# A drawn group's masks in smaller portions over six steps, and a longer TensorE warm-up in two places

**Profile.** One profiled execution on the slowest core, in us unless ns is written; L12 is line 12 of the kernel. 1 busy time (PEld: TensorE's weight loads), 2 busy tenths in 40 slices (PEclk: granted clock), 3 DMA queues, 4 the chain that ended last, 5 costly groups with the idle time before them and its releaser, 6 DMA issues.

```text
span 1002.6 us, 26156 instructions
## 1 busy us (share of the span) xinstructions
PE 889.7 (89%) x8897; PEld 716.7 (71%) x8897; DVE 732.5 (73%) x2599; ACT 258.1 (26%) x757; POOL 728.2 (73%) x746
## 2 busy tenths in 40 slices
PE   6789797989997989979898999879999989998896
PEld 4567585768776777858676887767887868776675
DVE  5776867686875778675878687686868886866765
ACT  3221321222231313231222222222212231222214
POOL 3777777776777777777777677777777777777760
PEclk9879999979999999998999999998999999999998
DMA  7332332322232323232232243232323223222221
GB/s 172 78 78 68 75 77 70 85 63 72 62 78 67 84 67 81 68 76 68 75 84 69 73 118 81 68 79 67 74 65 82 70 76 81 59 75 67 69 53 37
DMA packets 118443, 75.43 MB, mean 75 GB/s; under 512 B 78165, under 2 KB 105941, under 8 KB 118309
## 3 DMA queue, kind: packets, MB, share of 16 engines
q0 software_dynamic: 23488, 48.15, 18.3%
q1 hardware_dynamic: 91333, 24.26, 10.6%
q10 hardware_dynamic: 3488, 1.31, 0.5%
HBM read 69.97 MB, written 2.44 MB: 72 GB/s over the span
## 4 chain that ended last, share of the span: by engine, by line
PE 59%; POOL 12%; DVE 12%; issue 10%; DMA 4%; DVEq 1%; ACT 1%; POOLq 0%; SPq 0%
PE ps L979 15%; PE ps L897 14%; POOL xg L601 12%; PE ps L912 11%; PE ps L919 6%; PE ps L885 6%; PE ps L963 4%; DVE oh_key L1242 3%; PE ps L893 3%; DVE A L1215 2%; DMA xg<-xt_table,idx 2%; DVE msg L1198 1%; ACT fin_sq L730 1%; PE ps L861 1%; DMA w1n_sb<-W1n_two 1%
## 5 line engine op out<-in xcount | busy, mean ns | idle before, releaser
L601 POOL DMA_INDIRECT xg<-xt_table,idx x734 | 722.1, 984 | 243.6 <-issue 208.7
L712 ACT ACTIVATE hT<-ps,cols 128x256 f32<-128x256 f32 x202 | 95.6, 473 | 636.0 <-PE ps L885 631.9
L1242 DVE TENSOR_SCALAR oh_key<-iota_k,keyf 128x500 bf16<-128x500 f16 x808 | 245.5, 365 | 1.2 <-ACT keyf L696 1.2
L897 PE MATMUL ps<-w2e_bd,hT 128*128 128x128 f32 x1616 | 243.9, 296 | 0.0
L897 PEld LDWEIGHTS ps<-w2e_bd,hT 128*128 128x128 f32 x1616 | 204.3, 199 | 26.0 <-issue 2.0
L912 PE MATMUL ps<-oh_key,xg 128*128 128x500 bf16 x736 | 190.7, 382 | 1.0 <-DVE A L1257 1.0
L1257 DVE TENSOR_TENSOR A<-ps,A 128x500 f32 x202 | 136.2, 674 | 69.3 <-PE ps L912 67.1
L979 PE MATMUL ps<-A 128*128 128x192 bf16 x1800 | 169.1, 254 | 8.3 <-DVE A L1215 8.2
L979 PEld LDWEIGHTS ps<-A 128*128 128x128 bf16 x1800 | 155.8, 101 | 26.1 <-DVE A L1215 15.0
L919 PEld LDWEIGHTS ps<-oh_rel,msg 128*65 128x65 f32 x1616 | 126.6, 145 | 20.7 <-DVE msg L1198 20.5
L919 PE MATMUL ps<-oh_rel,msg 128*65 128x20 f32 x1616 | 126.3, 214 | 16.9 <-DVE msg L1198 16.8
(11 more groups left out here) (109 smaller groups left out, 411.8 us busy)
## 6 DMA issues: line engine op xcount, KB each, us to landing
ea<-ea_t SPq DMA_DIRECT2D x202, 64.0 KB
xg<-xt_table,idx POOLq DMA_INDIRECT x734
A<-src_rows SPq DMA_DIRECT2D x18, 256.0 KB
idx<-src_cols SPq DMA_DIRECT2D x202, 2.0 KB
xt_table<-ident_h ACTq DMA_DIRECT2D x1, 800.0 KB, 11.0
xt_table<-xt_sb SPq DMA_DIRECT2D x6, 128.0 KB, 2.0
A<-A SPq DMA_DIRECT2D x2, 384.0 KB
out<-acc SPq DMA_DIRECT2D x5, 128.0 KB
```

The lines of the kernel that those rows point to most:

```text
L601: nc.gpsimd.indirect_dma_start(out=rows[:, j, k, :], out_offset=None, in_=table[:, :], in_offset=bass.IndirectOffsetOnAxis(ap=index[:, j, ...
L712: nc.scalar.activation(hT[:, s, 0, :, :], z, ACT.Relu, bias=b1e_up[:, 0:1], scale=1.0 - SLOPE)
L897: mm = nc.tensor.matmul(ps_e[sl][:, a * P:(a + 1) * P], hT[:, sl, part, a, :], w2e_bd[:, :], start=False, stop=(a == 1 and part == 1))
L1242: nc.vector.tensor_scalar(oh_key[:, sl, k, :], iota_k[:, 0:KEYS], kf[:, KEY, k:k + 1], None, ALU.is_equal)
```

**Timings so far.**

- time, median of 3 (lowest to highest): 1012.96 us (1007.5 to 1013.18)
- the profiled execution's own time: 1004.45 us
- its span in the profile: 1002.6 us
- TensorE busy: 889.7 us (89%)
- VectorE busy: 732.5 us (73%)
- GpSimd busy: 728.2 us (73%)
- ScalarE busy: 258.1 us (26%)
- mean granted TensorE clock: 0.956
- chain of waits that ended last: PE 59%, POOL 12%, DVE 12%, issue 10%, DMA 4%

**Task.**

```python
x_t = leaky_relu(x @ W1n + b1n) @ W2n + b2n          # node MLP
e_t = leaky_relu(edge_attr @ W1e + b1e) @ W2e + b2e  # edge MLP
agg = segment_sum(x_t[src] * e_t * dp_scale, dst)
x1  = layernorm(x + layernorm(x + agg * res_w) * gamma + beta)
msum = segment_sum(x1[src], dst); deg = segment_sum(1, dst)
out = layernorm(x1 + concat([x1, msum / max(deg, 1)]) @ W.T + b)
```

**Patch.** The 25 masks of a drawn group are made in six steps and not five: five in the first, four in each other, and in each step part of them ahead of the sums' addition, part between it and the counts' addition, part behind that. They begin 11 steps before the group and not 9, the list of drawn groups moves by one (15, 25, ... 185), the low bits of the indices get a buffer of their own, and a wait of the DMA queue on the group before goes. TensorE's warm-up products go from 4 to 8 before the first layer of the table, and 4 more stand between its second and third chunk.

```diff
-WARM = 4
+WARM = 8
+KEEP = 4
...
-    DRAWN = list(range(14, 187, 10))
+    DRAWN = list(range(15, 187, 10))
...
-    MASKS_EACH = 5
+    LEAD = 11
+    MASK_PLAN = [(2, 2, 1)] + [(2, 1, 1)] * 5
...
-    MOVED = [g - 9 > NEAR[FREE[0] - 1][0] for g in DRAWN]
-    ROOMY = [g - 10 > NEAR[FREE[1] - 1][0] for g in DRAWN]
+    MOVED = [g - LEAD > NEAR[FREE[0] - 1][0] for g in DRAWN]
+    ROOMY = [g - LEAD > NEAR[FREE[1] - 1][0] for g in DRAWN]
...
         drawn_lof = cols[:, 11:11 + TILES]
+        drawn_lo = drawn_lof.bitcast(I32)
...
-                    for n in drawn_at(g + 10):
+                    for n in drawn_at(g + LEAD + 1):
 
                         wait_from(sp, node_found, n)
-                        wait_from(sp, hot_done, n)
...
-            for _ in range(WARM):
-                nc.tensor.matmul(ps[:, 7, 0:2 * P], ones[:, 0:P], ones[:, 0:2 * P], start=True, stop=True)
+            def warm(count):
+                for _ in range(count):
+                    nc.tensor.matmul(ps[:, 7, 0:2 * P], ones[:, 0:P], ones[:, 0:2 * P], start=True, stop=True)
+
+            warm(WARM)
...
             node_hidden(0)
             node_hidden(1)
+            warm(KEEP)
             pe.wait_ge(second_loaded, 16)
...
+            def masks_at(g, part):
+
+                for m, counts in enumerate(MASK_PLAN):
+                    for n in drawn_at(g + LEAD - m):
+                        first = sum(sum(x) for x in MASK_PLAN[:m]) + sum(counts[:part])
+                        masks(n, first, first + counts[part])
...
                     add_sums(g, sl, base)
+                    if isinstance(g, int):
+                        masks_at(g, 1)
                     add_counts(g, base)
+                    if isinstance(g, int):
+                        masks_at(g, 2)
...
-                        for n in drawn_at(g + 9):
+                        for n in drawn_at(g + LEAD):
                             find_nodes(n)
-                        for m in range(MASKS_EACH):
-                            for n in drawn_at(g + 9 - m):
-                                masks(n, m * MASKS_EACH, (m + 1) * MASKS_EACH)
+                        masks_at(g, 0)
```

More of the change, by code:

```diff
@@ L81, in gnn_kernel @@
     LAST_JOB = {g: NEAR.index((g - 5 + TILES - 1, -1, g, TILES - 1, 0, 0)) for g in DRAWN}
-    MASKS_EACH = 5
+    LEAD = 11
+    MASK_PLAN = [(2, 2, 1)] + [(2, 1, 1)] * 5
+    assert sum(sum(x) for x in MASK_PLAN) == BLKS
     XB, XC, XR = 8, (AC - PARTS * D, AC - 2 * PARTS * D), AC - 2 * PARTS * D
@@ L113, in gnn_kernel @@
     for g in DRAWN:
-        busy |= set(range(g - 10, g + 1))
+        busy |= set(range(g - LEAD - 1, g + 1))
     UNROLLED = {g // RING for g in busy}
@@ L213, in gnn_kernel @@
         fixed_home = (A[:, 0:TILES, XG0:AC].bitcast(F32), A[:, 0:TILES, XG0 + 2 * D:AC], A[:, 0:EARLY_BLKS, XR:XG0].bitcast(I32),
-                      A[:, 0, XR:XR + 2 * TILES].bitcast(I32), A[:, TILES:TILES + 2, XG0:AC].bitcast(I16))
+                      A[:, TILES:TILES + 2, XG0:AC].bitcast(I16))
         FB = FREE_BLKS[0]
         roomy_home = (A[:, FB:FB + TILES, 0:4 * D].bitcast(F32), A[:, FB:FB + TILES, 2 * D:4 * D],
-                      A[:, FB:FB + TILES, 4 * D:8 * D].bitcast(I32), A[:, FB, 8 * D:8 * D + 2 * TILES].bitcast(I32),
-                      A[:, FB + 1:FB + 3, 8 * D:12 * D].bitcast(I16))
+                      A[:, FB:FB + TILES, 4 * D:8 * D].bitcast(I32), A[:, FB + 1:FB + 3, 8 * D:12 * D].bitcast(I16))
         drawn_lof = cols[:, 11:11 + TILES]
+        drawn_lo = drawn_lof.bitcast(I32)
         part_col = cols[:, 15:16]
@@ L380, in drawn_src, with node_of @@
             return home(n)[2]
-        def drawn_lo(n):
+        def node_of(n):
             return home(n)[3]
-        def node_of(n):
-            return home(n)[4]
         def drawn_at(g):
@@ L1222, in find_low @@
                 dve.wait_ge(idx_landed[g % RING], 16 * (g // RING) + 16)
-                nc.vector.tensor_scalar(drawn_lo(n), idx[:, g % RING, :], P - 1, None, ALU.bitwise_and).then_inc(low_found, 1)
+                nc.vector.tensor_scalar(drawn_lo, idx[:, g % RING, :], P - 1, None, ALU.bitwise_and).then_inc(low_found, 1)
                 dve.wait_ge(low_found, n + 1)
-                link(nc.vector.tensor_copy(drawn_lof, drawn_lo(n)))
+                link(nc.vector.tensor_copy(drawn_lof, drawn_lo))
             def low_hots(n):
```

**Effect.** Run time went down by 1.2%.

| | before | after |
|---|---|---|
| time, median of 4 (lowest to highest), us | 1013.07 (1007.5 to 1014.58) | 996.66 (994.19 to 997.51) |
| the profiled execution's own time, us | 1004.45 | 997.04 |
| its span, us | 1002.6 | 995.2 |
| GpSimd's gathers, busy us, mean ns | 722.1, 984 | 707.9, 964 |
| gathers longer than 1.2 us (counted in the timelines) | 24 | 8 |

The ratio is 0.988, with a 95% interval of 0.9839 to 0.9921: faster by 1.2%, clear of the measurement's uncertainty, and the time lies outside the range of 1003 to 1018 us. Ratios and intervals here are taken over executions in the chip's faster state and differ by up to 0.4% from the quotients of the printed medians, 0.984 for this pair. The two profiled executions differ by 7.4 us and the medians by 16.4, because the profiled one of before was a quick one (1004.45 us against a median of 1013.07).

What follows compares the result with a forecast made beforehand. GpSimd's 734 gathers were taken to bound the kernel (942 us, plus 21.5 us start and about 38 us tail: 1002 us). Fewer gather waits, -3 us, and the warm-up, +2 us, gave -1 us: forecast 1011 us, range 1003 to 1018 us.

Steps and rivals of the forecast that it cites:

- GpSimd's gathers set the pace at a fixed 984 ns: Loop over 202 groups: 734 gathers, each busy 984 ns after about 0.30 us of issue, 942 us together.
- their 4 us of waits: Group loop: gathers' waits for TensorE's counts and VectorE's messages, 20.0 us in 53 places, less 0.30 us each.
- the sum that left a gain of over 1% a chance of 0.12: Whole kernel: gathers 942 us, start 21.5 us and tail about 38 us, 1002 us; faster by over 1%: chance 0.12.
- TensorE's waits cost time only where a gather waits for a buffer: Group loop: TensorE, with 59% of the chain of waits, costs time only where gathers wait for free buffers, about 4 us.
- the masks' rows fill waits behind the sums and counts and take TensorE's waits away: Mask steps: at most three masks before the sums, not five; most TensorE waits on VectorE go, -3 us at the end.
- the warm-up moves the first gather by +2 us: Kernel start: added warm-up products, less 1.5 us from a faster clock, delay the first gather and the end by 2 us.
- The strongest way to slower: Added warm-up products run slow, 2.9 + 3.8 us, and masks delay counts 0.3 us in some 20 of 108 steps: 1025 us.
- what the gathers wait, 3 us: Mask steps: of TensorE's removed waits only what the gathers waited reaches the end, -3 us.
- 942 us of gathers, 21.5 us of start and about 38 us of tail: Whole kernel: 734 x 1.284 us of gathers, table in HBM at 21.5 us, tail after the last: 1002 against 1002.6 us.

**Why the prediction was wrong.**

**The main cause of the gain.** Masks no longer stand in a row of five ahead of the two additions with which VectorE ends a group's step (the sums' and the counts'), for which TensorE and the freeing of buffers wait. In the changed kernel, with all masks of a step ahead of both additions, the time was 1008.75 us, 0.9937 (0.9905 to 0.9968) of the kernel before; with all of them behind both it was 996.78 us, 0.9803 (0.9746 to 0.9861). The changed kernel itself, with at most two ahead, took 996.66 us, 0.988. With one reduction of 0.41 us, whose result nobody reads, put ahead of the sums' addition in the 108 steps with masks, and nothing else touched, the changed kernel took 1014.77 us, 1.004 of the kernel before, though part of that may be the added work (44 us in steps in which VectorE was busy for 88% of the time) and not the delay. Over ten kernels (before, after, and eight variants of after), by one trace each, the ratio was 0.9937 or more wherever TensorE waited 60 us or more for the sums' addition, and 0.9921 or less wherever it waited 56 or less. With the wait for the messages added the order is less clean: 81.4 us at a ratio of 0.9976, and 83.0 at 0.9792. The gathers' busy time does not sort them: 711.0 us at a ratio of 1.0058, and 718.3 at 0.9921.

**That GpSimd's gathers set the pace at a fixed 984 ns, so that only their 4 us of waits could come back: wrong, and this step failed.** The reading "nothing shortens a gather" took a mean for a constant. 583 of the 734 took 0.96 us or less, and 24 took over 1.2. After the change the mean was 964 ns and the sum 14.2 us less, and the last gather ended at 962.33 us, not 972.59. A gather's length depends on what VectorE runs beside it: 240 added comparisons made the gathers 10.4 us longer in total, an equally long load of reductions 2.3. So the sum that left a gain of over 1% a chance of 0.12 was no bound. But longer gathers are only a small part of the time: those of the added comparisons cost about 3.5 us beside the reductions (999.53 and 996.05 us), against the 16 us of the change. The Trainium skill, SBUF — State Buffer, section "SBUF: two separate sides", says that GpSimd cannot write a DMA's descriptors while VectorE holds the shared ports; the long gathers beside comparisons agree, at 1.3 to 2.8 us against 0.94.

**That TensorE's waits cost time only where a gather waits for a buffer: wrong in the same step, and it matters most.** TensorE's three waits on VectorE (for the sums' addition, for messages, and for masks) fell by 11.6 us, while the gathers' waits for a buffer fell only from 20.0 to 15.5. Lateness, or the fuller steps that went with it, showed up in the gathers' own busy time as well: the delayed additions raised it from 707.9 to 723.0 us, while the gathers' waits for TensorE came to 16.2 us against 11.8. How lateness becomes longer gathers isn't settled. That a late VectorE then runs its comparisons without a gap, in a worse place for the gathers, fits the timelines, but no run isolates it.

**That the masks' rows fill waits behind the sums and counts and take TensorE's waits away: right in kind, too large in size.** Most of the waits were to go. TensorE's wait for the sums' addition fell from 60.3 to 50.2 us, that for the messages rose from 16.8 to 23.5, and the draws' wait for masks from 8.2 us to none. The last was worth nothing measurable: with the masks early but five in a row in front the kernel took 1011.47 us, 0.9976.

**That the warm-up moves the first gather by +2 us: right in sign, somewhat large.** It moved from 21.48 us to 22.02 in the trace of after, and to at most 23.31 in the eight traces with the long warm-up: +0.5 to +1.8 us. The eight products took 5.11 us and not 7.6, since the later ones ran faster, and the layer's eight matmuls took 2.26 us and not 3.78. What the prediction missed is what the old warm-up risks: with it, one trace shows the clock at 0.50 from 10 us on and the first gather at 28.02 us. In the median the long warm-up brought no gain that shows: without it 0.9792 (0.9745 to 0.9839), with it 0.988 (0.9839 to 0.9921).

**The strongest way to slower, slow warm-up products and masks that hold up the counts' addition by 0.3 us in 20 steps: did not come.** The first gather moved by 0.5 to 1.8 us, and the time fell. The second half named the right kind of cost, a late addition, but for the masks put between the additions alone. The change also took masks from ahead of both, and that gain was priced only at what the gathers wait, 3 us.

**That 942 us of gathers, 21.5 us of start and about 38 us of tail make up the span: right in sum by luck.** From the first gather's start to the last one's end the kernel before took 951.1 us, and the tail was 30.0. Of the gathers' waits beyond 0.30 us each, 4 were priced and another 5.0 stood under issue (208.7 us in 679). The masks did not stay at 303 ns either: 315, and their busy time, less what overlaps, rose from 108.1 to 131.5 us.

**What to carry to other kernels.**

Before a mean duration is used as a bound, look at its spread and at what runs beside the long ones: a GpSimd gather of 0.94 us took up to 2.8 beside rows of VectorE comparisons. Spread alone is not the price, though: ask a run what it costs. In an in-order engine's step, put work that nobody waits for behind what others wait for: masks ahead of the additions or behind them, the same work, made 1008.75 or 996.78 us, and 0.41 us ahead of the sums' addition in 108 steps moved the ratio from 0.988 to 1.004, while 61 us of work in emptier steps didn't. Part of what the 0.41 us cost may be that those steps were full already. Where two busy engines wait for each other, the one that looks full is not proof that the others are free; a run that delays one hand-over says which matters.

**What the runs showed of the hardware.**

- GpSimd's indirect gather of 128 rows took 0.94 us when VectorE was partly idle (mean 0.946) and up to 2.77 us in the trace of before. It depends on the kind of VectorE instruction: over 734 gathers, 240 added comparisons of 16-bit data raised their sum from 707.9 to 718.3 us, reductions of nearly the same total length to 710.2. Comparisons alongside are not enough for a long gather: 22 of 214 that ran beside them were over 1.2 us.
- VectorE's masks of 128x512 overlap in a row: five took 1.08 us, a lone one 0.28 or 0.42 us.
- TensorE's clock fell to 0.50 near 10 us, after 1.90 us without work (it was busy for 2.78 of the 5 us from 5 to 10), and the rows show 0.50 from 10 to 25 us, in which TensorE was busy for 14.87 us. With eight warm-up products ahead of the table's first layer and four more in the place of that gap, it held 0.99 or 1.00 up to 20 us in all eight traces that have them; with the short warm-up the trace of before held 1.00 as well. The Trainium skill, TensorE: Matmul & The Clock Gate, section "What's actually happening", says that "the default state is throttled, and activity releases the throttle". The new kernel's start agrees with it. The rows of the other start do not agree (busy, and still at 0.50), and there the measurement decides.
